# Routing slots computed ahead of the gates' softmax, low gathers split in two, and eight expert weight blocks cast ahead instead of seven

## The chip, the cores and the metric

One Trainium2 chip, all 8 cores, one program on each. A core takes 1024 of the 8192 tokens of the second half of the layer. The metric is the device time of the slowest core in microseconds. A core has TensorE (PE), VectorE (DVE), ScalarE (ACT), GpSimd (POOL), SyncE (SP) and 16 DMA engines, which move what POOL and SP issue.

## The reference, cut to what matters

A layer of linear attention and a mixture of experts, on 8192 tokens of 2048 features:

```
x = layernorm(x + attention(x) @ Wo.T)
h = x @ down_w + down_b                               # 2048 -> 1024
logits = x @ router_w + router_b - 1e-7 * cost        # 8 experts
topv, topi = top_k(softmax(logits), 2)
gate = softmax(topv)
out = sum over k of gate[k] * expert[topi[k]](h)      # gelu(gelu(h) @ w1 + b1) @ w2 + b2
out = out + 0.1 * shared(h)                           # the same form, 1024 wide
out = out @ up_w + up_b + gelu(x) @ core_w + core_b
x = layernorm(x + out)
```

The eight experts have 1024, 2048, 3072, 4096, 1024, 2048, 3072 and 4096 hidden features, w1 is 1024 x hidden and w2 hidden x 1024. All inputs are f32.

## The kernel before

**Stages, in PE's order.** Keys, values and the attention state (to 196 us of the profiled execution); queries and heads (to 265); the output projection Wo in 32 tiles, `n` 0 to 31 (to about 390); `down_tile(d)`, 16 tiles of h, with the router between them; the shared expert's first GEMM, 16 tiles (to 489); the experts; the shared expert's second GEMM, the combination of the experts' rows, and the up projection (`last_stage`). Matmuls are in bf16 with f32 sums.

**Experts.** They are cut into 20 groups of 1024 hidden features, `GROUPS`, in the order of experts 3, 2, 1, 0, 4, 5, 6, 7. Group g has two weight blocks of 1024 x 1024: `EX0 + 2*g` (w1) and `EX0 + 2*g + 1` (w2). Tiles of the transposition of the residual and of the core GEMM (`x2b @ core_w`) are done between the groups.

**Weights and the queue of POOL.** Every weight lies in HBM in f32 and is cast to bf16 by the DMA that loads it. A block is four DMAs, each reading 1 MB and writing 512 KB. POOL issues them all, in one fixed order. In the first half of the program that is a list written out in `gpsimd(e)`; from the experts on it is `RING`, a plan of loads by half blocks (two DMAs each), each with the semaphore value that tells that PE has left the place in SBUF. Each place is loaded again as soon as PE has left it. The chip's scatters and gathers with indices (indirect DMA) are in POOL's order as well. SP issues the other transfers: inputs, residuals, rows of the experts in (`rows_in`) and out (`rows_out`), and the results.

**Casting ahead.** For the blocks in `CAST` (w2 of groups 13 to 19) POOL copies f32 weights to a bf16 scratch `wb` in HBM early in the program (`cast`, four DMAs a block, 1 MB read and 512 KB written each). Later their load reads 512 KB of bf16 for each DMA in place of 1 MB of f32. The copies are issued in four parts, `CAST_PARTS`: three blocks behind the first two Wo blocks; one between the third Wo block (`block("S", WO[2], ...)`) and the fourth (`block("B0", WO[3], ...)`); two behind the fourth; one (L1889) between `ring(RING[0:3])` and `ring(RING[3:6])`, which is when the down projection has begun. Behind `ring(RING[3:6])` POOL waits for the flag and the slots, and issues the 16 scatters.

**Routing.** On DVE a chain of small operations (`chain`, each waits for the one before): the logits' two largest, masks, the counts `M9` and `cM` (`s_m9`); PE sums them to positions in each expert's list with two matmuls behind `down_tile(11)` (`s_pos`); `pr`, `p1` and ACT's exponentials are the softmax; `slt` are the two slots of each token (`s_slot`); `flg` tells whether an expert's list has overflown (`s_flag`), which it does not with these inputs. POOL waits for `s_flag`, reads `flg`, waits for `s_slot`, and scatters 8 x 2 tiles of rows of gelu(h) to `xg` by slot. A tile of rows, `grow(ti)`, is made by PE's transposes and a copy of ACT or DVE; those of `ti` 4 to 7 come with the first tiles of the shared expert. When all scatters have landed (`s_scat` 256) SP reads the first expert's rows back (`ms<-xg`) and PE transposes them (L585).

**The end.** Each token has a low and a high slot. When all rows but those of the last expert are out, POOL gathers the low rows of the 8 tiles (`rB<-yd,slt`), which the last expert can't hold; when all are out, the high rows of tiles 0 to 3 (`ms<-yd,slt`); then come three of the four half blocks of the up projection (`rC`, `rC`, `rE`, two DMAs each), the high rows of tiles 4 to 7, each when DVE has combined a tile of the first four (`combine`, L173), and the last half block (`rE`). The up projection's PE order is `nu` 0 to 31; with tokens' tiles 0 to 3 first, `nu` 0 to 3 need the first half block, 4 to 7 the second, 8 to 11 the third and 12 to 15 the fourth.

Of the kernel before, what the change touches and what calls it, by code (L numbers as in the profile page):

```python
# [12 lines left out]
ALU = mybir.AluOpType  # L13
AX = mybir.AxisListType
# [14 lines left out]
ORDER = [3, 2, 1, 0, 4, 5, 6, 7]  # L29
BASE = [sum(CAP[f] for f in ORDER[:ORDER.index(e)]) for e in range(NE)]  # L30
MAIN = sum(CAP)
# [10 lines left out]
EX0 = 17  # L42
# [11 lines left out]

CAST = [EX0 + 2 * g + 1 for g in range(13, 20)]
CAST_PARTS = [CAST[0:3], CAST[3:4], CAST[4:6], CAST[6:7]]

# [92 lines left out]
def mm(e, o, lt, r, a, z, skip=False):  # L154
    return e.matmul(o, lt, r, start=a, stop=z, skip_group_check=skip)  # L155
# [6 lines left out]
def tt(e, o, a, b, op):  # L162
    return e.tensor_tensor(o, a, b, op)  # L163


def ts(e, o, a, s1, s2, o1, o2=None):
    if o2 is None:
        return e.tensor_scalar(o, a, s1, None, o1)  # L168
    return e.tensor_scalar(o, a, s1, s2, o1, o2)  # L169
# [6 lines left out]
def build_nc():  # L176
# [16 lines left out]
    yd = nc.dram_tensor("yd", [ROWS, L], F32, kind="Internal")  # L193
    wb = nc.dram_tensor("wb", [len(CAST), 2, 128, 4096], BF16, kind="Internal")

    stx = contextlib.ExitStack()

    def sb(name, shape, dt):
        return stx.enter_context(nc.sbuf_tensor(name, list(shape), dt))

    def sem(name):
        return stx.enter_context(nc.semaphore(name))

    bank = [stx.enter_context(nc.psum_tensor(f"bk{i}", [128, 512], F32))
            for i in range(8)]
# [36 lines left out]
    flg = sb("flg", (128, 1), I32)  # L242
# [8 lines left out]
    capc = cf[:, 336:344]  # L251
# [12 lines left out]
    def msl(a, n=512):  # L264
        return ms[:, a:a + n]
# [8 lines left out]
    t1 = [msl(1024), msl(1536)]  # L274
# [48 lines left out]
    def x2b(th, oc):  # L323
        return slot[f"B{1 - th}"][:, oc * 512:(oc + 1) * 512]
# [40 lines left out]
    def glo(ti):  # L365
        return rB[:, ti * 1024:(ti + 1) * 1024]
# [38 lines left out]
    def wbq(blk, q):  # L405
        return wb.ap()[CAST.index(blk), q // 2, :,
                       (q % 2) * 2048:(q % 2) * 2048 + 2048]
# [21 lines left out]
    RING, GELU = ring_plan()  # L429
    HALF, CORE_W = {}, {}  # L430
    for kind, what, place, _free in RING:
# [3 lines left out]
        else:  # L435
# [12 lines left out]
    s_glo = [sem(f"low_in{i}") for i in range(2)]  # L448
# [21 lines left out]
    s_g, s_gra, s_rx = sem("gelu_h"), sem("row_act"), sem("route_exp")  # L470
    s_lg, s_grd, s_r = sem("logits_t"), sem("row_dve"), sem("route")
    s_pr, s_te, s_m9, s_p1 = (sem("route_pr"), sem("route_te"), sem("route_m9"),
                              sem("route_p1"))
    s_slot, s_flag, s_wc = sem("slots"), sem("flag"), sem("wc")
# [20 lines left out]
    f_ld = s_ld["A0"]  # L495
    f_zero, n_cast = s_cast, 16 * 4 * len(CAST)
    f_t, f_a, f_b = s_k, s_v, s_kv
# [54 lines left out]
    def rt(i):  # L552
        return ms[:, 5120 + i * 64:5184 + i * 64]

    def r3(a):
        return a.rearrange("p (t e) -> p t e", e=8)
# [4 lines left out]
    lg, e1, mk1, lg2, mk2, wk_, pr, Mf = [rt(i) for i in range(8)]  # L561
# [5 lines left out]
    sm = ms[:, 5728:5736]  # L567
    p1 = ms[:, 5736:5744]
    t_e = ms[:, 5744:5752]
    sf = ms[:, 5752:5768]  # L570
    lt = ms[:, 6000:6008]
    ov = ms[:, 5768:5776]
    ovm = ms[:, 5776:5777]
# [5 lines left out]
    def tensor(e):  # L579
        def wait_load(p):  # L580
            e.wait_ge(p[0], p[1])
# [90 lines left out]
        for n in range(32):  # L672
            th, f = n // 16, n % 16
# [40 lines left out]
        for n in range(32):  # L714
            th, oc = n // 16, n % 16
# [39 lines left out]
        def down_tile(d):  # L755
            th, lc = DOWN[d]
            e.wait_ge(s_g, d - 2)
            wait_load(DN[lc // 4][lc % 4])
            for jc in range(16):
                if d == 8:  # L760
                    e.wait_ge(s_xb, 17 + jc)
                a = (lc % 4) * 2048 + jc * 128
                t = mm(e, bank[d % 3][:], slot[DS[lc // 4]][:, a:a + 128],
                       x2b(th, jc), jc == 0, jc == 15)
            t.then_inc(s_dn, 1)
# [49 lines left out]
        down_tile(10)  # L815
        grow_tile(2)
        grow_tile(3)
        down_tile(11)

        e.wait_ge(s_lg, 2)  # L820
        e.wait_ge(s_m9, 1)
        mm(e, bank[3][:, 0:72], oneb, cM, True, False)
        mm(e, bank[3][:, 0:72], trib, M9, False, True).then_inc(s_pos, 1)
        for d in range(12, 16):
            down_tile(d)


        for z in range(16):
            th, hc = z // 8, z % 8
# [208 lines left out]
        reg = e.value_load(flg[0:1, 0:1])  # L1038
        with e.If(reg < 1):
            last_stage(dict(emptied))  # L1040
        reg = e.value_load(flg[0:1, 0:1])
# [212 lines left out]
    def vector(e):  # L1254
# [54 lines left out]
        for n in range(32):  # L1309
            th, f = n // 16, n % 16  # L1310
# [63 lines left out]
        for n in range(32):  # L1374
            th, oc = n // 16, n % 16
# [49 lines left out]
        def chain(make, signal=s_r):  # L1425
            nonlocal done, nr
            e.wait_ge(*done)
            if signal is s_r:
                nr += 1
                done = (s_r, nr)  # L1430
            else:
                done = (signal, 1)
            make().then_inc(signal, 1)
# [4 lines left out]
        def red(o, a, op):  # L1438
            return e.tensor_reduce(o, r3(a), AX.X, op)
# [22 lines left out]
        chain(lambda: e.tensor_copy(cM, cMf))  # L1462
        chain(lambda: e.memset(M9, 0.0))
        chain(lambda: e.tensor_copy(M9[:, 0:64], Mf), s_m9)
        e.wait_ge(s_rx, 1)
        chain(lambda: red(sm, pr, ALU.add))
        chain(lambda: e.reciprocal(sm, sm))
        e.wait_ge(s_rx, 2)
        chain(lambda: tt(e, p1, t_e, sm, ALU.mult))
        chain(lambda: tt(e, p1, p1, sm, ALU.subtract), s_p1)  # L1470
        e.wait_ge(s_pos, 1)
        chain(lambda: tt(e, sl, bank[3][:, 0:72], sbase, ALU.add))
        chain(lambda: tt(e, ov, bank[3][:, 64:72], capc, ALU.subtract))
        chain(lambda: tt(e, ge, sl[:, 0:64], capb, ALU.is_ge))
        chain(lambda: tt(e, ge, ge, dlt, ALU.mult))
        chain(lambda: tt(e, sl[:, 0:64], sl[:, 0:64], ge, ALU.add))
# [4 lines left out]
        chain(lambda: tt(e, lt, sf[:, 0:8], sf[:, 8:16], ALU.is_lt))  # L1481
        chain(lambda: tt(e, slt[:, 0:8], sf[:, 0:8], sf[:, 8:16], ALU.min))
        chain(lambda: tt(e, slt[:, 8:16], sf[:, 0:8], sf[:, 8:16], ALU.max), s_slot)
        chain(lambda: e.tensor_reduce(ovm, ov, AX.X, ALU.max))
        chain(lambda: ts(e, ovm, ovm, 0.0, None, ALU.max))
        chain(lambda: e.tensor_copy(flg[:], ovm), s_flag)
        e.wait_ge(s_rx, 3)
        chain(lambda: ts(e, sm, t_e, 1.0, None, ALU.add))
        chain(lambda: e.reciprocal(sm, sm))
# [70 lines left out]
        for gi, (ex, g) in enumerate(GROUPS):  # L1560
# [9 lines left out]
            for i in range(2 * n):  # L1570
# [3 lines left out]
                src = bank[3 + nm % 3][0:m, :]  # L1574
# [18 lines left out]
        reg = e.value_load(flg[0:1, 0:1])  # L1593
# [60 lines left out]
        for nu in range(33):  # L1654
            if nu < 32:
                ti, oq = up_at(nu)
# [10 lines left out]
            if nu:  # L1667
                ti, oq = up_at(nu - 1)
# [3 lines left out]
            if nu > 1:  # L1672
                ti, oq = up_at(nu - 2)
# [148 lines left out]
    def gpsimd(e):  # L1822
# [28 lines left out]
        block("E", WO[1], WO0 + 1)  # L1851
        cast(CAST_PARTS[0])
        e.wait_ge(s_q, 20)
        block("S", WO[2], WO0 + 2)
        cast(CAST_PARTS[1])
        e.wait_ge(s_hn, 16)
        e.wait_ge(s_kv, 16)
        block("B0", WO[3], WO0 + 3)
        cast(CAST_PARTS[2])
        e.wait_ge(s_w, 16)  # L1860
# [6 lines left out]
        def ring(loads):  # L1867
            for kind, what, place, free in loads:
                e.wait_ge(FREE[free[0]], free[1])
                if kind == "core":  # L1870
                    w, ld = CORE_W[what]
                    e.dma_start(two(w), wsrc(CO0 + what // 4,
                                             what % 4)).then_inc(ld[0], 16)
                    continue
                w, ld = HALF[what]
                if what[0] in CAST:
                    e.wait_ge(s_cast, n_cast)
                for q in range(2):
                    if what[0] in CAST:
                        e.dma_start(w[:, q * 2048:(q + 1) * 2048],  # L1880
                                    wbq(what[0], 2 * what[1] + q)
                                    ).then_inc(ld[q][0], 16)
                    else:
                        e.dma_start(two(w[:, q * 2048:(q + 1) * 2048]),  # L1884
                                    wsrc(what[0], 2 * what[1] + q)
                                    ).then_inc(ld[q][0], 16)

        ring(RING[0:3])
        cast(CAST_PARTS[3])  # L1889
        ring(RING[3:6])  # L1890
# [3 lines left out]
        reg = e.value_load(flg[0:1, 0:1])  # L1894
# [27 lines left out]
        def gather(signal, dst, src, i):  # L1922
            e.indirect_dma_start(
                dst, None, src, bass.IndirectOffsetOnAxis(
                    ap=slt[:, i:i + 1], axis=0)).then_inc(signal, 16)

        def gather_low(src, th):
            for ti in range(4 * th, 4 * th + 4):
                gather(s_glo[th], glo(ti), src, ti)

        def gather_high(src, th):
            for ti in range(4 * th, 4 * th + 4):
# [6 lines left out]
            e.wait_ge(s_ys[i], NYL[i])  # L1939
        reg = e.value_load(flg[0:1, 0:1])  # L1940
        with e.If(reg < 1):
            gather_low(yd.ap()[0:BASE[ORDER[-1]], :], 0)
            gather_low(yd.ap()[0:BASE[ORDER[-1]], :], 1)
        reg = e.value_load(flg[0:1, 0:1])
        with e.If(reg > 0):
            over_gpsimd(e)
# [1 line left out]
            e.wait_ge(s_ys[i], NYS[i])  # L1948
        reg = e.value_load(flg[0:1, 0:1])
        with e.If(reg > 0):  # L1950
            gather_low(yd.ap(), 0)
            gather_high(yd.ap(), 0)
            gather_low(yd.ap(), 1)
        reg = e.value_load(flg[0:1, 0:1])
        with e.If(reg < 1):
            gather_high(yd.ap()[0:MAIN, :], 0)
        ring(RING[-4:-1])
        reg = e.value_load(flg[0:1, 0:1])
        with e.If(reg > 0):
            gather_high(yd.ap(), 1)  # L1960
        reg = e.value_load(flg[0:1, 0:1])
# [205 lines left out]
```

## Time and profile before

| | us |
|---|---|
| median of 3 runs (two of them 1135.16 and 1137.96, the third 1263.17) | 1137.96 |
| the profiled execution | 1135.93 |
| its span on the slowest core, core 6 | 1134.3 |
| spans of cores 0 to 3 | 1133.0, 1132.9, 1128.1, 1124.5 |
| spans of cores 4 to 7 | 1134.0, 1134.1, 1134.3, 1134.0 |
| PE busy in it | 1026.3 (90%) |
| DVE, ACT, POOL busy | 428.7, 278.1, 229.9 |

The profiled execution lasts 1.6 us more than its longest span. One run in three took 1263 us, far above the two others; the comparison goes by those. All times below are from the start of core 6's span. PE's busy share is an average over stages: in some PE is the last to be ready, in others the DMA is, and the rows below are to tell them apart.

### The profile page before, as it was taken

The numbers are of one execution on the slowest core, as the hardware profiler recorded it, in microseconds if no ns is written. First come the engines' busy times: TensorE is split into PE (matmuls) and PEld (weight loads), VectorE is DVE, ScalarE is ACT, GpSimd is POOL, SyncE is SP. The second block draws the span as 40 slices with busy tenths as digits, with TensorE's granted clock in tenths as the row PEclk, the third lists the DMA queues.
The fourth block names the chain that finished last, engine by engine and source line by source line (L and its number), as shares of the span: only waits on it lengthen the run. The fifth ranks groups of instructions, "written<-read, shape, count | busy, mean of one in ns | idle before, by whom it ended". The sixth has DMA issues, their size and how long they took to land.

```text
span 1134.3 us, 19393 instructions; the slowest of 8 cores (1124.5 to 1134.3 us)
## 1 busy us (share of the span) xinstructions
PE 1026.3 (90%) x7056; PEld 590.7 (52%) x7130; DVE 428.7 (38%) x673; ACT 278.1 (25%) x488; POOL 229.9 (20%) x320
## 2 busy tenths in 40 slices
PE   5899999998989999978899889988998988899895
PEld 2344444443434435446678666553666776664342
DVE  0333343645669883115421212132121221122595
ACT  0110033442232354327321111101111111112225
POOL 8110220102012210621222212111211222243100
PEclk9999999999999999989999989999998998999898
DMA  9999999999999999799999999999999999999919
GB/s 147 171 182 166 169 198 133 164 160 197 186 118 131 153 136 125 181 191 165 169 175 172 173 177 172 193 208 168 201 165 217 201 215 215 219 198 285 201 56 247
DMA packets 95782, 201.42 MB, mean 178 GB/s; under 512 B 7089, under 2 KB 11953, under 8 KB 95682
## 3 DMA queue, kind: packets, MB, share of 16 engines
q0 software_dynamic: 77248, 161.50, 88.6%
q1 hardware_dynamic: 18434, 38.58, 11.6%
q8 instruction: 64, 1.05, 0.4%
q14 instruction: 36, 0.29, 0.1%
HBM read 306.74 MB, written 42.21 MB: 308 GB/s over the span
## 4 chain that ended last, share of the span: by engine, by line
PE 61%; DMA 29%; issue 3%; DVE 3%; POOL 2%; ACT 1%; ACTq 0%; POOLq 0%; DVEq 0%; SPq 0%
PE bk L155 59%; DMA rC<-wts 12%; DMA rE<-wts 7%; DMA rA<-x 3%; DMA rS<-wts 3%; DMA ms<-yd,slt 1%; PE bk L870 1%; DMA ms<-xg 1%; DMA xg<-rC,slt 1%; DMA yd<-ms 1%; ACT ms L159 1%; POOL xg L1911 1%; DVE rA L1542 0%; DVE ms L169 0%; DVE rC L163 0%
## 5 line engine op out<-in xcount | busy, mean ns | idle before, releaser
L159 ACT ACTIVATE rC<-bk,sml 128x192 bf16<-128x192 f32 (+3 forms) x160 | 76.8, 481 | 398.1 <-PE bk L155 398.1
L155 PE MATMUL bk<-rC 128*128 128x512 bf16 (+5 forms) x856 | 144.1, 327 | 19.0 <-DMA rC<-wts 18.0
L155 PE MATMUL bk<-rD,rB 128*128 128x128 bf16 x2048 | 122.4, 222 | 10.5 <-DMA rD<-wts 8.4
L155 PEld LDWEIGHTS bk<-rD,rB 128*128 128x128 bf16 x2048 | 119.3, 100 | 16.5 <-issue 15.0
L155 PEld LDWEIGHTS bk<-rC 128*128 128x128 bf16 (+1 forms) x864 | 83.2, 102 | 75.5 <-issue 35.8
L163 DVE TENSOR_TENSOR rA<-rA,bk 128x512 f32<-128x512 f32 x64 | 43.6, 682 | 193.4 <-PE bk L155 193.2
L155 PE MATMUL bk<-rC,rE 128*128 128x192 bf16 (+3 forms) x605 | 86.0, 301 | 9.3 <-DMA rE<-wts 9.2
L155 PE MATMUL bk<-rE,rC 128*128 128x512 bf16 (+1 forms) x349 | 79.3, 380 | 5.0 <-DMA rE<-wts 2.7
L155 PE MATMUL bk<-rD,rA 128*128 128x512 bf16 x250 | 61.6, 395 | 16.9 <-DMA rA<-x 16.6
L155 PEld LDWEIGHTS bk<-rC,rE 128*128 128x128 bf16 x608 | 56.9, 100 | 35.9 <-issue 11.8
L1884 POOL DMA_DIRECT2D rC<-wts x56 | 40.1, 726 | 145.9 <-PE bk L155 144.8
L159 ACT ACTIVATE ms<-ms 128x512 f32<-128x512 f32 (+2 forms) x51 | 30.8, 606 | 117.7 <-DVE ms L168 77.9
L155 PE MATMUL bk<-rC,rS 128*128 128x512 bf16 (+4 forms) x317 | 54.6, 330 | 5.2 <-DMA rS<-wts 5.0
L1582 DVE COPY ms<-bk 128x512 f32<-128x512 f32 (+1 forms) x44 | 30.3, 689 | 76.3 <-PE bk L155 76.3
L155 PE MATMUL bk<-rA 128*128 128x512 bf16 x250 | 58.7, 379 | 0.3
L155 PE MATMUL bk<-rE,rA 128*128 128x512 bf16 x251 | 58.6, 379 | 0.4
L155 PEld LDWEIGHTS bk<-rE,rC 128*128 128x128 bf16 (+1 forms) x360 | 34.7, 100 | 46.3 <-issue 9.5
L163 DVE TENSOR_TENSOR ms<-ms,bk 128x512 f32<-128x512 f32 (+1 forms) x52 | 35.6, 685 | 60.5 <-PE bk L155 60.4
L1884 POOL DMA_DIRECT2D rE<-wts x50 | 35.8, 724 | 98.5 <-PE bk L155 97.1
L155 PEld LDWEIGHTS bk<-rD,rA 128*128 128x128 bf16 x256 | 25.0, 101 | 47.8 <-issue 23.2
L155 PE MATMUL bk<-rC,rD 128*128 128x512 bf16 (+1 forms) x219 | 47.3, 366 | 1.6 <-DVE rC L163 1.1
L1534 DVE COPY rC<-bk 128x1024 bf16<-128x1024 bf16 (+1 forms) x22 | 12.8, 615 | 93.7 <-PE bk L585 93.7
(154 smaller groups left out, 1292.8 us busy)
## 6 DMA issues: line engine op xcount, KB each, us to landing
rC<-wts POOLq DMA_DIRECT2D x64, 512.0 KB, 25.5
rE<-wts POOLq DMA_DIRECT2D x62, 512.0 KB, 26.2
rD<-wts POOLq DMA_DIRECT2D x32, 512.0 KB, 23.7
rS<-wts POOLq DMA_DIRECT2D x32, 512.0 KB, 30.0
wb<-wts POOLq DMA_DIRECT2D x28, 512.0 KB, 61.8
rA<-x POOLq DMA_DIRECT2D x16, 512.0 KB, 47.6
rA<-x SPq DMA_DIRECT2D x8, 1024.0 KB, 31.6
yd<-ms SPq DMA_DIRECT2D x16, 512.0 KB, 9.3
```

What stands on the lines that cost most here:

```text
L155: return e.matmul(o, lt, r, start=a, stop=z, skip_group_check=skip)
L159: return e.activation(o, i, f, **kw)
L163: return e.tensor_tensor(o, a, b, op)
L870: t = e.transpose(bank[bks[k]][:, j * 128:(j + 1) * 128], y1(th, 4 * q + j)[:, k * 128:(k + 1) * 128], idf)
L1534: e.tensor_copy(dst, src).then_inc(s_xc, 1)
L1582: e.tensor_copy(dst, src).then_inc(s_ye, 1)
L1884: e.dma_start(two(w[:, q * 2048:(q + 1) * 2048]), wsrc(what[0], 2 * what[1] + q)).then_inc(ld[q][0], 16)
L1911: e.indirect_dma_start(xg.ap(), bass.IndirectOffsetOnAxis(ap=slt[:, k * 8 + ti:k * 8 + ti + 1], axis=0), grow(ti), None).then_inc(s_scat, 16)
```

## The change

Four edits.

1. `CAST` begins with group 12, so eight blocks are copied ahead; the four parts hold 3, 0, 3 and 2 blocks. No copy is issued between the third and the fourth Wo block; one more is issued behind the fourth and one more at L1889.
2. PE's two matmuls for the positions come ahead of `down_tile(11)`.
3. On DVE the flag and the slots come ahead of the softmax, and the flag ahead of the slots.
4. Low gathers are issued for tiles 0 to 5 at the old place; those of tiles 6 and 7 behind the first two half blocks of the up projection.

```
-CAST = [EX0 + 2 * g + 1 for g in range(13, 20)]
-CAST_PARTS = [CAST[0:3], CAST[3:4], CAST[4:6], CAST[6:7]]
+CAST = [EX0 + 2 * g + 1 for g in range(12, 20)]
+CAST_PARTS = [CAST[0:3], CAST[3:3], CAST[3:6], CAST[6:8]]
...
         grow_tile(3)
-        down_tile(11)
         e.wait_ge(s_lg, 2)
         e.wait_ge(s_m9, 1)
         mm(e, bank[3][:, 0:72], oneb, cM, True, False)
         mm(e, bank[3][:, 0:72], trib, M9, False, True).then_inc(s_pos, 1)
+        down_tile(11)
...
         chain(lambda: e.tensor_copy(M9[:, 0:64], Mf), s_m9)
-        e.wait_ge(s_rx, 1)
-        (softmax: sm, p1, s_p1)
         e.wait_ge(s_pos, 1)
+        (flag: ov, ovm, flg, s_flag)
         (slots: sl ... slt, s_slot)
-        (flag)
+        e.wait_ge(s_rx, 1)
+        (softmax)
         e.wait_ge(s_rx, 3)
...
         with e.If(reg < 1):
-            gather_low(yd.ap()[0:BASE[ORDER[-1]], :], 0)
-            gather_low(yd.ap()[0:BASE[ORDER[-1]], :], 1)
+            gather_low(yd.ap()[0:BASE[ORDER[-1]], :], 0, 6)
...
             gather_high(yd.ap()[0:MAIN, :], 0)
-        ring(RING[-4:-1])
+        ring(RING[-4:-2])
+        reg = e.value_load(flg[0:1, 0:1])
+        with e.If(reg < 1):
+            gather_low(yd.ap()[0:MAIN, :], 6, 8)
+        ring(RING[-2:-1])
```

In parentheses stand operations that only move.

## Rows read from the trace of the kernel before

**Rows 1.** The page: the chain that ended last, shares by engine.

```profile
PE 61%; DMA 29%; issue 3%; DVE 3%; POOL 2%; ACT 1%; ACTq 0%; POOLq 0%; DVEq 0%; SPq 0%
```

**Rows 2.** Windows: us, busy (instructions) by engine, PE clock, DMA share, GB/s.

```profile
440.00:470.00 30.00, 29.84 (x175) 15.12 (x177) 8.50 (x41) 13.87 (x20) 12.81 (x14) 1.00 0.68 138
480.00:1000.00 520.00, 459.42 (x4238) 326.18 (x4258) 119.39 (x190) 100.91 (x206) 108.12 (x158) 0.96 1.06 189
```

**Rows 3.** Timeline of POOL, 395 to 480 us: start, us, instruction, idle before.

```profile
445.95 1.42 POOL L1884 DMA_DIRECT2D rD<-wts  x2 [21.54 <-PE bk L155]
455.64 1.06 POOL L1911 DMA_INDIRECT xg<-ms,slt  x1 [8.27 <-issue]
...
476.41 0.96 POOL L1911 DMA_INDIRECT xg<-rC,slt  x1 [0.30 <-issue]
```

**Rows 4.** Timeline of SP around 485 us.

```profile
485.06 11.25 SPq L2008 DMA_DIRECT2D ms<-xg  x6
```

**Rows 5.** Tile ms, POOL, 393 to 395 us: starts and landing.

```profile
L1884 POOL DMA_DIRECT2D ms<-wts x2: 707/719/731, 393.7 to 394.4; - x2
...
DMA to landing us min/median/max: 16.8/17.9/19.0
```

**Rows 6.** Tile wb, POOL, 395 to 398 us: the four copies issued at L1889.

```profile
L1831 POOL DMA_DIRECT2D wb<-wts x4: 721/722/724, 395.1 to 397.1; - x4
...
DMA to landing us min/median/max: 23.8/30.8/37.8
```

**Rows 7.** Tile rS and tile rC, POOL, 808 to 823 us: group 12's w2.

```profile
L1884 POOL DMA_DIRECT2D rS<-wts x2: 706/716/725, 808.1 to 808.8; - x2
...
DMA to landing us min/median/max: 30.9/32.2/33.4
...
L1884 POOL DMA_DIRECT2D rC<-wts x2: 706/716/725, 820.9 to 821.6; - x2
...
DMA to landing us min/median/max: 25.1/26.1/27.1
```

**Rows 8.** Tile wb, POOL, 993 to 1003 us: loads of a block cast ahead.

```profile
L1880 POOL DMA_DIRECT2D rE<-wb x2: 553/557/561, 993.6 to 994.2; - x2
...
DMA to landing us min/median/max: 15.8/16.1/16.3
...
L1880 POOL DMA_DIRECT2D rE<-wb x2: 536/536/536, 1001.8 to 1002.4; - x2
...
DMA to landing us min/median/max: 9.9/10.7/11.5
```

**Rows 9.** Timeline of DVE, 425 to 455 us: counts (s_m9) and flag (s_flag).

```profile
441.27 0.19 DVE L1464 CAST ms<-ms 128x64 bf16<-128x64 f32 x1
...
453.46 0.15 DVE L1486 CAST flg<-ms 128x1 int32<-128x1 f32 x1
```

**Rows 10.** Timeline of PE: position matmuls, first transposes of the experts' rows.

```profile
445.23 0.23 PE L155 MATMUL bk<-ms,sml 128*128 128x72 bf16 x2
...
493.75 1.01 PE L585 MATMUL bk<-sml,ms 128*128 128x128 bf16 x8 [5.07 <-DMA ms<-xg]
```

**Rows 11.** Timeline of PE, the up projection's start and its fourth half block.

```profile
1058.08 16.42 PE L155 MATMUL bk<-rC 128*128 128x512 bf16 x62 [4.39 <-DMA rC<-wts]
...
1081.64 3.61 PE L155 MATMUL bk<-rE,rC 128*128 128x512 bf16 x15 [0.23 <-DMA rE<-wts]
```

**Rows 12.** Window behind that start, columns as in rows 2.

```profile
1058.00:1062.00 4.00, 3.92 (x10) 1.44 (x10) 0.62 (x1) 1.60 (x2) 0.00 (x0) 0.50 1.06 172
```

**Rows 13.** Tile rE, POOL, 1055 to 1056 us: the up projection's last load.

```profile
L1884 POOL DMA_DIRECT2D rE<-wts x2: 787/796/805, 1054.6 to 1055.4; - x2
...
DMA to landing us min/median/max: 24.4/25.3/26.1
```

**Rows 14.** Tile rB, POOL, 1010 to 1021 us: the eight low gathers.

```profile
L1923 POOL DMA_INDIRECT rB<-yd,slt x8: 937/939/1006, 1011.0 to 1019.8; - x8
...
DMA to landing us min/median/max: 14.7/19.2/23.9
```

More of the change, by code:

```diff
@@ L1464, in vector @@
         chain(lambda: e.tensor_copy(M9[:, 0:64], Mf), s_m9)
-        e.wait_ge(s_rx, 1)
[L1466 to L1470, printed above, removed]
         e.wait_ge(s_pos, 1)
+        chain(lambda: tt(e, ov, bank[3][:, 64:72], capc, ALU.subtract))
+        chain(lambda: e.tensor_reduce(ovm, ov, AX.X, ALU.max))
+        chain(lambda: ts(e, ovm, ovm, 0.0, None, ALU.max))
+        chain(lambda: e.tensor_copy(flg[:], ovm), s_flag)
         chain(lambda: tt(e, sl, bank[3][:, 0:72], sbase, ALU.add))
-        chain(lambda: tt(e, ov, bank[3][:, 64:72], capc, ALU.subtract))
         chain(lambda: tt(e, ge, sl[:, 0:64], capb, ALU.is_ge))
@@ L1483, in vector @@
         chain(lambda: tt(e, slt[:, 8:16], sf[:, 0:8], sf[:, 8:16], ALU.max), s_slot)
-        chain(lambda: e.tensor_reduce(ovm, ov, AX.X, ALU.max))
-        chain(lambda: ts(e, ovm, ovm, 0.0, None, ALU.max))
-        chain(lambda: e.tensor_copy(flg[:], ovm), s_flag)
+        e.wait_ge(s_rx, 1)
+        chain(lambda: red(sm, pr, ALU.add))
+        chain(lambda: e.reciprocal(sm, sm))
+        e.wait_ge(s_rx, 2)
+        chain(lambda: tt(e, p1, t_e, sm, ALU.mult))
+        chain(lambda: tt(e, p1, p1, sm, ALU.subtract), s_p1)
         e.wait_ge(s_rx, 3)
@@ L1925, in gather, with gather_low @@
                     ap=slt[:, i:i + 1], axis=0)).then_inc(signal, 16)
-        def gather_low(src, th):
-            for ti in range(4 * th, 4 * th + 4):
-                gather(s_glo[th], glo(ti), src, ti)
+        def gather_low(src, t0, t1):
+            for ti in range(t0, t1):
+                gather(s_glo[ti // 4], glo(ti), src, ti)
         def gather_high(src, th):
@@ L1950, in gpsimd @@
         with e.If(reg > 0):
-            gather_low(yd.ap(), 0)
+            gather_low(yd.ap(), 0, 8)
             gather_high(yd.ap(), 0)
-            gather_low(yd.ap(), 1)
         reg = e.value_load(flg[0:1, 0:1])
```

## The prediction

> **What bounds the kernel now.** I read the chain that ended last first: PE holds 61% of it and transfers 29% [rows 1], so PE's busy share of 90% does not settle the matter. The DMA windows come next: from 480 to 1000 us the 16 DMA engines are busy throughout, share 1.06 (packets overlap a little, so 1.0 and above is full) [rows 2]. POOL's loads in that stretch land 25 to 33 us after issue [rows 7], where one near its end, behind a shorter line, takes 9.9 [rows 8]. So POOL issues early enough, and the transfers stand in line. The sum of DMA work sets the pace there, and PE's waits only show it. From 440 to 470 us the share is 0.68: 0.32 x 30 = **9.6 us** in which the engines had nothing to do [rows 2]. The page's slices show no other of that size ahead of the last load.
>
> The line is served in order. The two `ms` loads go out by 394.4 and the second lands at 394.4 + 19.0 = 413.4 [rows 5]; the four copies behind them go out by 397.1 and the last lands at 397.1 + 37.8 = 434.9 [rows 6]. The last scatter leaves POOL at 476.4 [rows 3] and SP's reads, which wait for all scatters, start at 485.1 [rows 4]. Scatters, copies and POOL's loads share this line.
>
> The Trainium skill (DMA: Bandwidth & Descriptors, Queues, rings and completion order) says that each DMA engine consumes one row's ring in order. The landings above agree with it.
>
> **Edit 1, one more block cast ahead.** Six blocks are copied in the first half before and after the edit, only in another order: one of them moves from before the fourth Wo block to behind it. The line is full there and no PE wait of that stretch is for a transfer on this core, so I take this move at nothing; if it were not covered, the fourth Wo block would be the one to gain, which lands earlier. What counts is L1889: eight copies in place of four. Price of four: 434.9 - 413.4 = **21.5 us** of the line [rows 5, 6]. Lower bound: a plain load's rate, from rows 7 (839.0 to 848.7 for three steps, 3.2 each), 13 us for four.
>
> What the copies give back is group 12's w2. Its four loads land at 808.1 + 30.9 = 839.0, 842.2, 846.0 and 821.6 + 27.1 = 848.7: 3.2 us each, 12.9 for four [rows 7]. Four loads from `wb` land at 1009.4, 1010.5, 1011.7 and 1013.9: 1.5 us each, 6.0 for four [rows 8]. Gain **6.9 us**.
>
> So the line carries 21.5 - 6.9 = 14.6 us more work. The hole of 9.6 us takes part of it, since with eight copies in front the line holds work right through 440 to 470. Remainder **5.0 us** of later end of the DMA stream.
>
> The Trainium skill (HBM Reference, Specifications (TRN2)) gives a core about 358 GB/s when both cores of a pair stream. A copy moves 1.57 MB through HBM, so four would take 17.6 us by it, and the remainder would be an estimated 1 us. The rows' 21.5 us stands in the sum.
>
> **Edits 2 and 3, earlier slots.** PE's position matmuls start at 445.2 [rows 10]. Ahead of `down_tile(11)` they start some 3.5 us earlier (16 matmuls of 0.22); the counts they wait for are there at 441.27 + 0.19 = 441.5 [rows 9], when PE comes to them at about 441.8, so I charge PE nothing. A slip of some tenths there is hidden, as PE idles 5.07 us before the first transposes [rows 10]. The flag is set at 453.6 [rows 9] and comes four chained operations behind the positions, 0.3 us each: about 443.5; the slots twelve later, 447.5. The softmax follows, with ACT's exponentials done meanwhile; its users are far off. POOL is held by the rD load until 447.4 [rows 3], then reads the flag; before, 455.6 - 453.6 = 2.0 us passed to the first scatter. So the first scatter goes out near 449.5, 6 us earlier. Now POOL issues without a break from 455.6 to 477.4, a scatter each 0.96 + 0.30 us [rows 3]. Issued sooner, the second eight come to tiles that the shared expert's first matmuls have yet to free, so the last goes out between 0 and 6 us earlier; I take the middle, **3 us**. By itself this would bring the rows 3 us earlier and take 3 of PE's 5.07 us.
>
> But the scatters now stand behind the second block's copies. The line at 440 to 470 is later by 21.5 us less the hole of 9.6: all scatters land at 485.1 + 21.5 - 9.6 = **497.0**. The earlier issue is worth nothing then, since the line holds work from before. First transposes: 493.75 + 11.9 = 505.7, and PE, done with the shared expert at 493.75 - 5.07 = 488.7, waits 17 us in place of 5. This does not add to the 5.0 us: PE and the line are both 11.9 us late behind it, the line stays full, every load goes out when PE leaves its place, and the line gets 6.9 us back at group 12. At the end of the experts both are 5.0 us late.
>
> **Edit 4, the split.** The eight low gathers land from 1011.0 + 14.7 = 1025.7 to 1019.8 + 23.9 = 1043.7 (the two ends with their own starts), seven steps, 2.6 us each [rows 14]; two less ahead of the up projection's loads is 5 us. PE waits 4.39 us for the first of them [rows 11], and with its clock at 0.50, the lower level (1.2 GHz), from 1058 to 1062 [rows 12] it loses some 2.5 us more. Both go. But the total ahead of the fourth half block is the same, and that lands at 1055.4 + 26.1 = 1081.5 against PE's start on it at 1081.64, an idle of 0.23 us [rows 11, 13]. PE, 4.4 + 2.5 us earlier at `nu` 0, comes to `nu` 8 and 12 too early: it waits there for what it saved (5 to 7 us), and the low clock follows that wait. So the split moves the wait and gives nothing; I add **2.5 us** for the low clock, as the wait before was spent with the loss already in the time up to 1081.6.
>
> The two gathers behind the second half block cost POOL some 4 us of issue, while its loads there stand more than 17 us in line: nothing.
>
> **Sum.** The fourth half block lands 5.0 us later, the low clock behind it costs 2.5: +7.5 us on the profiled 1135.93, 1143.4. The runs' median is 2.0 above the profiled execution and their lowest 0.8 below, so I take **1143.5**.
>
> **Rivals.**
>
> *The copies are cheap* (0.2). If four copies behind each other cost what loads do, 13 us, the sum of the line is 13 - 9.6 - 6.9 = -3.5, the scatters land 3.4 us late, and with the low clock unchanged the time is 1132 to 1135. For it: a copy reads no more than a load does, and rows 6 are one place on one core. Against it: they are the same instructions in the same place.
>
> *The split pays* (0.1). If the fourth half block has room (its transfers might be delayed by a single slow ring, and not by the sum), PE keeps its 4.4 + 2.5 us: 1135.9 + 5.0 - 6.9 = 1134. Against it: 26 us from issue to landing [rows 13].
>
> *PE stays late* (0.15), the slower side. The stream can give 6.9 us back only if PE's places come free early enough. If behind the later rows PE itself is the last to be ready, in the experts' stretch with the turns and the core GEMM, the 11.9 us stay: 1135.9 + 11.9 + 2.5 = 1150, and with the copies a quarter dearer, 27 us, 1156. It decides where the loads' time from issue to landing falls under some 10 us between 500 and 1000; rows 7 have 25 to 33, which speaks against it.
>
> *The change does not do what it says* (0.05): PE meets the position matmuls before the counts are there, or POOL's wait for the flag is not what held it; slots no earlier. As the copies hide the slots anyway, the time is that of the forecast.
>
> **How the numbers follow.** Forecast 0.5 with 0.05 of the last case, 1139 to 1148. The faster-leaning two, 0.3, reach from 1130 to 1136; the slower one 1148 to 1156. The range for 8 in 10: 1130 to 1151. A difference of 2% (23 us), about what a measurement of this kernel can tell from none, is out of reach of nearly all of it: faster 0.02 (1113 or less would need all gains and no cost), slower 0.03 (1161: the copies at 27 us, nothing given back, and the low clock more often), within 0.95.
>
> **What would show it.** In the profile after: 32 copies, the last landing near 457; SP's first read of rows at 497 in place of 485; PE's idle before the first transposes near 17 us; the DMA share of 440 to 470 at 1.0; group 12's four w2 loads in 6 to 7 us; no wait at the first half block of the up projection, and 5 us or more at the third and fourth. The prediction is wrong if the scatters pass the copies, if the DMA share in 480 to 1000 falls below 1, or if the end of the last load is not later than 1081.5.

## Result and the profile after

| | before | after |
|---|---|---|
| median of the timed runs, us | 1137.28 | 1143.62 |
| the profiled execution, us | 1135.93 | 1144.3 |
| longest span, us | 1134.3 (core 6) | 1142.7 (core 4) |
| shortest span, us | 1124.5 (core 3) | 1127.2 (core 7) |
| ratio of the times, 95% interval | | 1.0044 [1.0031, 1.0058] |

The change costs 0.44%, which is 5.0 us (3.5 to 6.6) of 1137.3. The forecast was 1143.5, 7.5 us above the profiled execution of before. The two medians differ by 6.3 us; disturbed runs are left out of the ratio and not of these medians, so the ratio counts. That the median of after, 1143.62, stands beside the forecast of 1143.5 is luck: the forecast has a larger cost on a lower start.

The rows of after are core 4's, those of before are core 6's, as these were the slowest of their executions. Where one core could mislead, I give the other cores as well.

The chain of waits hardly moved: one point from PE to transfers, against [rows 1].

```profile
PE 60%; DMA 30%; issue 3%; DVE 2%; POOL 2%; ACT 2%; ACTq 0%; POOLq 0%; DVEq 0%; SPq 0%
```

Windows of after, with the columns of [rows 2]. The hole is gone: share 1.03 from 440 to 470 where it was 0.68. In the mean of the eight cores it is 1.03 against 0.64; before, the hole was 8.1 to 12.9 us by core, 10.8 in the mean. PE's busy time from 480 to 1000 is 8.3 us less, and that is its late start at the experts.

```profile
440.00:470.00 30.00, 29.84 (x175) 15.06 (x177) 9.12 (x44) 14.37 (x20) 14.73 (x16) 1.00 1.03 138
480.00:1000.00 520.00, 451.12 (x4205) 322.19 (x4225) 118.29 (x188) 101.43 (x207) 107.40 (x158) 0.97 1.06 191
```

The timeline of POOL. Eight copies go out where [rows 6] had four. The first scatter leaves at 449.8 and the last at 473.9, against 455.6 and 476.4 in [rows 3].

```profile
396.52 5.47 POOL L1831 DMA_DIRECT2D wb<-wts  x8
...
447.40 1.43 POOL L1884 DMA_DIRECT2D rD<-wts  x2 [21.59 <-PE bk L155]
449.80 1.05 POOL L1911 DMA_INDIRECT xg<-ms,slt  x1 [0.97 <-issue]
...
473.89 0.96 POOL L1911 DMA_INDIRECT xg<-rC,slt  x1 [0.30 <-issue]
```

Two answers by tile, the `ms` loads ahead of the copies and the copies: starts, then time from issue to landing. The second `ms` load lands at 395.8 + 22.6 = 418.4, the last copy at 401.2 + 55.7 = 456.9. So eight copies take 38.5 us of the line, 4.8 each. [Rows 5, 6] gave 21.5 for four, 5.4 each. The profiled core was the dearest there. The same reading on all eight cores of before gives 12.9 to 21.5 us for four, 18.1 in the mean. On the five cores of after whose landings are recorded, eight take 35.7 to 39.4, 38.3 in the mean, so the second four cost 20.2.

```profile
L1884 POOL DMA_DIRECT2D ms<-wts x2: 716/720/725, 395.1 to 395.8; - x2
...
DMA to landing us min/median/max: 18.6/20.6/22.6
...
L1831 POOL DMA_DIRECT2D wb<-wts x8: 726/734/752, 396.5 to 401.2; - x8
...
DMA to landing us min/median/max: 24.8/40.6/55.7
```

The chain in order of time, its step at the last scatter: start, us, what. Issued 2.5 us earlier than before, the scatter takes 21.3 us to land where it took 8.7 [rows 3, 4].

```profile
473.89 21.31 DMA xg<-rC,slt
```

The timelines of SP and PE. The rows are read at 495.3 (485.1 in [rows 4]), and PE stands idle for 13.3 us before the first transposes (5.07 in [rows 10]).

```profile
495.32 10.83 SPq L2010 DMA_DIRECT2D ms<-xg  x6
...
443.18 0.23 PE L155 MATMUL bk<-ms,sml 128*128 128x72 bf16 x2
503.35 1.01 PE L585 MATMUL bk<-sml,ms 128*128 128x128 bf16 x8 [13.27 <-DMA ms<-xg]
```

On this chain all eight cores agree. SP's first read of the rows is at 483.6 in the mean of the cores before and 493.4 after. Before, cores 4 to 7 waited 4.1 to 5.8 us ahead of these transposes and cores 0 to 3 waited 1.5 or less. After, each of the eight waits 11.8 to 14.6, and the transposes start 9.2 us later in the mean.

Group 12's w2 in an answer by tile: the last load from HBM's f32 lands at 811.7 + 32.6 = 844.3, the last of the four from `wb` at 830.3 + 20.9 = 851.3. That is 7.0 us for four, against 12.9 in [rows 7].

```profile
L1884 POOL DMA_DIRECT2D rE<-wts x2: 703/714/725, 811.0 to 811.7; - x2
...
DMA to landing us min/median/max: 29.7/31.2/32.6
...
L1880 POOL DMA_DIRECT2D rC<-wb x2: 531/531/531, 829.8 to 830.3; - x2
...
DMA to landing us min/median/max: 19.7/20.3/20.9
```

The up projection, PE's timeline on the profiled core 4. At the first half block PE no longer waits for a transfer (4.39 us in [rows 11]) but 2.66 us for DVE. At the third it waits 3.52 for the load.

```profile
1062.55 13.77 PE L155 MATMUL bk<-rC 128*128 128x512 bf16 x62 [2.66 <-DVE rC L168]
1079.84 13.65 PE L155 MATMUL bk<-rE,rC 128*128 128x512 bf16 x47 [3.52 <-DMA rE<-wts]
```

Windows around that second wait: in the first window the granted clock is 0.61, and from 1082 to 1086, with PE busy without a break, it is 0.54, near the lower level (1.2 GHz). [Rows 12] had 0.50 behind the wait at the first half block. On this core the loss has moved by 20 us and is still there.

```profile
1078.00:1082.00 4.00, 2.16 (x6) 0.80 (x7) 0.00 (x0) 0.00 (x0) 0.00 (x0) 0.61 0.94 169
1082.00:1086.00 4.00, 4.00 (x12) 1.40 (x11) 1.29 (x2) 0.00 (x0) 0.00 (x0) 0.54 0.26 59
```

Core 4 is not typical here. On the seven other cores of after PE waits 1.9 to 4.9 us for the load at the fourth half block; only core 5 has a wait at the third too (1.9). None but core 4 waits for DVE at the first; they wait 0.8 to 1.0 for ACT. PE's timeline on core 3:

```profile
1076.89 7.07 PE L155 MATMUL bk<-rE,rC 128*128 128x512 bf16 x32
1088.19 5.29 PE L155 MATMUL bk<-rE,rC 128*128 128x512 bf16 x16 [4.23 <-DMA rE<-wts]
```

The last load by tile: it lands at 1060.1 + 29.6 = 1089.7, where [rows 13] had 1081.5. That is two cores against each other. Core by core, on the four for which both landings are recorded, it is 7.5 us later on core 4 (1082.2 before), 6.0 on core 5, 2.6 on core 6 (1084.1 after) and 5.9 earlier on core 7, whose span is the shortest.

```profile
L1884 POOL DMA_DIRECT2D rE<-wts x2: 783/800/816, 1059.4 to 1060.1; - x2
...
DMA to landing us min/median/max: 27.9/28.8/29.6
```

### The profile page after: what moved, and what is told of

Same layout as the page of the kernel before. It is cut to its first block, busy times and chain, and to the rows that moved or that the text cites. A ratio compares the mean times of both kernels' runs of the same rounds, so it can differ in the third digit from the quotient of the medians.

```text
span 1142.7 us, 19402 instructions; the slowest of 8 cores (1127.2 to 1142.7 us)
## 1 busy us (share of the span) xinstructions
PE 1021.6 (89%) x7056; PEld 588.7 (52%) x7130; DVE 428.9 (38%) x673; ACT 278.2 (24%) x488; POOL 231.3 (20%) x324
## 4 chain that ended last, share of the span: by engine, by line
PE 60%; DMA 30%; issue 3%; DVE 2%; POOL 2%; ACT 2%; ACTq 0%; POOLq 0%; DVEq 0%; SPq 0%
PE bk L155 58%; DMA rC<-wts 9%; DMA rS<-wts 5%; DMA rE<-wts 5%; DMA rA<-x 3%; DMA rD<-wts 3%; DMA xg<-rC,slt 2%; DMA rE<-wb 2%; PE bk L870 1%; DMA ms<-xg 1%; DMA yd<-ms 1%; ACT ms L159 1%; POOL xg L1911 1%; DVE rA L1542 0%; DVE ms L169 0%
## 5 line engine op out<-in xcount | busy, mean ns | idle before, releaser
L155 PE MATMUL bk<-rC 128*128 128x512 bf16 (+5 forms) x856 | 142.0, 326 | 19.3 <-DMA rC<-wts 15.6
L155 PE MATMUL bk<-rE,rC 128*128 128x512 bf16 (+1 forms) x349 | 82.2, 389 | 11.8 <-DMA rE<-wts 7.5
L155 PE MATMUL bk<-rC,rE 128*128 128x192 bf16 (+3 forms) x605 | 82.3, 293 | 7.4 <-DMA rE<-wts 7.2
L1534 DVE COPY rC<-bk 128x1024 bf16<-128x1024 bf16 (+1 forms) x22 | 12.8, 614 | 99.7 <-PE bk L585 99.7
```

Of the source, the lines that this page charges most:

```text
L1534: e.tensor_copy(dst, src).then_inc(s_xc, 1)
```

## Experiments

Each edit alone first, then the block count on either side, then the place of the copies, then the tail. The theory under test is the line's sum. All were timed in five rounds beside the kernel before. The first four kernels (each edit alone, and the change with seven blocks) shared runs of it with a median of 1136.40 us; the next three (copies behind, nine and six blocks) 1136.74; the last two (the tail, and the slots again) 1142.62. Microseconds of a difference are the ratio times that median.

**Eight blocks alone** (edit 1). The diff against before:

```
-CAST = [EX0 + 2 * g + 1 for g in range(13, 20)]
-CAST_PARTS = [CAST[0:3], CAST[3:4], CAST[4:6], CAST[6:7]]
+CAST = [EX0 + 2 * g + 1 for g in range(12, 20)]
+CAST_PARTS = [CAST[0:3], CAST[3:3], CAST[3:6], CAST[6:8]]
```

> Edit 1 alone, on the kernel before. Theory (one line of transfers, end set by the sum of its work): four more copies at the beginning of the down projection cost some 21 us of the line, the hole takes 9.6, group 12's loads give back 7: +5 us, and the whole change's +6 to +7 is nearly all this edit's. The scatters go out as before, first at 455, but land at about 495, and the first transposes start near 503 on the slowest core. Rival (the cost comes from the gathers split or the slots, not from the copies): no difference from before, or a gain.

Measured 1144.22 us, ratio 1.0052 [1.0036, 1.0068], +5.9 us. The whole change has 1.0044, and the two intervals overlap: edit 1 by itself costs as much as the whole change. In POOL's and PE's timelines (core 2) the first scatter is as late as in [rows 3], and PE waits 16.6 us for the rows.

```profile
456.17 1.06 POOL L1911 DMA_INDIRECT xg<-ms,slt  x1 [8.26 <-issue]
...
505.80 1.01 PE L585 MATMUL bk<-sml,ms 128*128 128x128 bf16 x8 [16.57 <-DMA ms<-xg]
```

**Earlier slots alone** (edits 2 and 3, seven blocks as before). The diff against before, with the softmax's operations in parentheses:

```
-        down_tile(11)
         ...positions...
+        down_tile(11)
...
         e.wait_ge(s_pos, 1)
+        (flag), (slots)
+        e.wait_ge(s_rx, 1)
+        (softmax)
```

> Edits 2 and 3 alone, seven blocks copied in the old places. Theory: first scatter 6 us earlier (449 to 450), last 3 us earlier; with no extra copies in the line the rows land 3 us earlier, PE waits 2 us in place of 5, and the loads behind the scatters go out 3 to 4 us earlier too: -3 us, 1133 to 1134. Rival (the late part of the program is bound by the sum of the DMA work alone, whose start the slots don't move): 0.

Measured 1132.15 us, ratio 0.996 [0.9945, 0.9974], **4.5 us faster**. Run again on another chip:

> The kernel of slots_only once more, for comparison with slots_tail on the same chip: 1132, ratio 0.996 to the kernel before.

Measured 1137.79 against 1142.62, ratio 0.9953 [0.9935, 0.9971]. The gain is a result of its own, and this kernel beats both. SP's and PE's timelines on core 6 (the core of [rows 4, 10]): the rows are read 7.2 us earlier and PE starts on them at 489.4, without a wait, where it started at 493.75. In the mean of the eight cores the rows are read 4.3 us earlier and PE starts 3.1 us earlier. The window on core 6 shows what the line gets from it: the earlier scatters fill the larger part of the hole, share 0.87 where [rows 2] had 0.68.

```profile
477.87 13.13 SPq L2008 DMA_DIRECT2D ms<-xg  x6
...
489.42 0.95 PE L585 MATMUL bk<-sml,ms 128*128 128x128 bf16 x16
...
440.00:470.00 30.00, 29.98 (x177) 15.05 (x176) 8.19 (x40) 13.73 (x19) 15.36 (x17) 1.00 0.87 169
```

In the mean of the cores the share from 440 to 490 leaves 5.6 us idle, where before it left 11.0. The 5.4 us of idle time that were filled are near the gain of 4.5 (3.0 to 6.2). So the rival, that the slots do not move a sum, is out, and the sum itself explains the gain: work that leaves earlier fills idle time of the line. No core waits more than 0.4 us for the rows, where cores 4 to 7 waited 4.1 to 5.8. PE's earlier start by 3.1 us would explain nearly as much, and no run separates the two. The prediction had 3 us for this "by itself".

**The split alone** (edit 4). The diff against before:

```
-            gather_low(yd.ap()[0:BASE[ORDER[-1]], :], 0)
-            gather_low(yd.ap()[0:BASE[ORDER[-1]], :], 1)
+            gather_low(yd.ap()[0:BASE[ORDER[-1]], :], 0, 6)
...
-        ring(RING[-4:-1])
+        ring(RING[-4:-2])
+        reg = e.value_load(flg[0:1, 0:1])
+        with e.If(reg < 1):
+            gather_low(yd.ap()[0:MAIN, :], 6, 8)
+        ring(RING[-2:-1])
```

> Edit 4 alone. Theory of the prediction: the wait of 4.4 us at the first half block of the up projection is gone, one of 5 to 7 us comes at the third and fourth, and the time is between 0 and +2.5 us. Rival (the last load has room): -4 to -7 us.

Measured 1137.96, ratio 1.0014 [1.0001, 1.0027], +1.6 us. The rival that the split pays is out. Core by core before, PE waited for the first half block on five cores (2.2 to 4.6 us) and for a later one on four (0.2 to 3.7). With the split, it waits for the first on two (2.2 and 2.6) and for a later one on all eight (0.6 to 4.6). In the mean per core the wait at the first fell from 2.4 to 0.6 us and that at the later ones rose from 0.9 to 3.4. So the wait moved; 5 us or more, as expected, it was nowhere. PE's timeline on the profiled core 0, with 2.61 us at the first half block, 0.43 at the third and 3.98 at the fourth:

```profile
1055.66 15.63 PE L155 MATMUL bk<-rC 128*128 128x512 bf16 x64 [2.61 <-DMA rC<-wts]
1071.72 7.07 PE L155 MATMUL bk<-rE,rC 128*128 128x512 bf16 x32 [0.43 <-DMA rE<-wts]
1082.77 5.30 PE L155 MATMUL bk<-rE,rC 128*128 128x512 bf16 x16 [3.98 <-DMA rE<-wts]
```

The windows (core 0) show that last wait and the clock behind it, 0.62; the 16 matmuls take 5.30 us where 16 at full clock take 3.62. The same windows hold something not expected: the DMA share is 0.12 in the four microseconds in which PE waits for a load. The load's last bytes are outstanding while the engines are nearly idle. It is so before as well (core 6: share 0.13 from 1078 to 1082, landing 1081.5) and in after (core 4: 0.09 from 1086 to 1090, landing 1089.7). What the rival named as its reason, transfers held up by something other than the sum, is thus there to be seen; the gain that it promised is not.

```profile
1078.00:1082.00 4.00, 0.79 (x4) 0.17 (x2) 4.00 (x5) 0.00 (x0) 0.00 (x0) 1.00 0.12 23
1082.00:1086.00 4.00, 3.23 (x8) 1.19 (x9) 0.70 (x2) 0.00 (x0) 0.00 (x0) 0.62 0.00 1
```

**The change with seven blocks.** The diff against after:

```
-CAST = [EX0 + 2 * g + 1 for g in range(12, 20)]
-CAST_PARTS = [CAST[0:3], CAST[3:3], CAST[3:6], CAST[6:8]]
+CAST = [EX0 + 2 * g + 1 for g in range(13, 20)]
+CAST_PARTS = [CAST[0:3], CAST[3:3], CAST[3:6], CAST[6:7]]
```

> The changed kernel with seven blocks copied (3, 0, 3 and 1), so edits 2 to 4 and the move of one block behind the fourth output block. Theory: the sum of slots_only and split_only, -3 to 0 us against the kernel before, some 7 to 10 us faster than the changed kernel; scatters land near 481, and the move by itself costs nothing. Rival (eight blocks are not the cost): as slow as the changed kernel, +6 us.

Measured 1133.55, ratio 0.9979 [0.9962, 0.9996], -2.4 us. Three things follow. One block is worth +7.4 us (4.9 to 9.9) between this kernel and the change (1.0044 - 0.9979). Against the earlier slots alone it is 2.1 us slower: the split's 1.6, and 0.5 for the block that moved from before to behind the fourth Wo block, which is nothing that can be told from zero. And the slots with the split gain 2.4 us with seven blocks and 0.9 with eight (1.0044 against 1.0052). These two differ by less than their error, so the times alone do not show that eight blocks hide the slots. The rows do: they are read 4.3 us earlier by the slots alone with seven blocks, and 1.3 earlier with eight (493.4 in after, 494.7 in eight blocks alone, means of eight cores). The window on core 7 shows that a hole is still open.

```profile
440.00:470.00 30.00, 28.67 (x160) 13.81 (x159) 8.91 (x45) 12.70 (x19) 12.77 (x14) 1.00 0.73 163
```

**The second block's copies behind the scatters.** If late rows set the time, four copies moved behind the last scatter should mend it. If the line's sum does, they should cost more, as they no longer stand in the hole. The diff against after:

```
-CAST_PARTS = [CAST[0:3], CAST[3:3], CAST[3:6], CAST[6:8]]
+CAST_PARTS = [CAST[0:3], CAST[3:3], CAST[3:6], CAST[6:7]]
...
                 ring(RING[7:8])
+                cast(CAST[7:8])
```

> The changed kernel with the eighth block's four copies issued behind the last scatter, not ahead of them. Theory (the end is set by the sum of the line's work): the scatters land near 481 and the first transposes start near 490, 13 us sooner than in the changed kernel, and yet the time hardly falls: the copies stand ahead of the experts' loads, the line has a hole of some 4 to 6 us again ahead of the scatters, so +4 to +12 us against the kernel before, about that of the changed kernel or a few us more. Rival (the changed kernel is slow because the experts' rows come late): -2 us against the kernel before, some 8 us faster than the changed one.

Measured 1152.11, ratio 1.0126 [1.01, 1.0152], +14.3 us, and 9.3 (6 to 13) above the change itself. This is the experiment that decides between the line's sum and the late rows. POOL's, SP's and PE's timelines (core 5): the rows are read at 477.8, where core 5 read them at 483.4 before, and PE meets them at 489.2 without a wait. No core waits more than 0.3 us. The kernel is slower all the same.

```profile
475.36 2.79 POOL L1831 DMA_DIRECT2D wb<-wts  x4
...
477.84 12.37 SPq L2011 DMA_DIRECT2D ms<-xg  x5
...
489.19 0.61 PE L585 MATMUL bk<-sml,ms 128*128 128x128 bf16 x8
```

The window 440 to 470 has its hole back, with a share of 0.91 (the earlier scatters fill a part). Between 520 and 1000 us PE's waits for transfers are larger, by the list of waits with us, times and longest: 19.4, 16.2 and 13.2 us, where after has 11.2, 15.6 and 7.1 for the same three.

```profile
440.00:470.00 30.00, 30.00 (x178) 15.11 (x177) 9.03 (x43) 13.66 (x19) 15.49 (x17) 1.00 0.91 173
...
PE bk L155 <- DMA rE<-wts: 19.4, 10, 4.5
PE bk L155 <- DMA rC<-wts: 16.2, 12, 2.7
PE bk L155 <- DMA rD<-wts: 13.2, 2, 8.9
```

In the mean of the eight cores the share from 440 to 490 leaves 5.6 us idle again, where after leaves none. That is about the lower end of the 9.3; what the rest is stays open. Against the change with seven blocks, the block behind the scatters costs 16.7 us (13 to 20), where ahead of them it cost 7.4. Its full price by the line is 13.3: four copies at 4.8, less the 5.9 that it gives back. The +14.3 lies above the +4 to +12 that was expected, with an interval (11.4 to 17.3) that reaches into it.

**Nine blocks.** No hole is left for a third block at L1889, so it should cost its full price less its gain, 19.3 to 21.5 less some 6. The diff against after:

```
+CAST = [EX0 + 2 * g + 1 for g in range(11, 20)]
+CAST_PARTS = [CAST[0:3], CAST[3:3], CAST[3:6], CAST[6:9]]
```

> The changed kernel with nine blocks copied (3, 0, 3 and 3). Theory: the hole is used up, so a further block costs its full 21.5 less 7: +14 to +15 us against the changed kernel, about +20 against the kernel before (ratio 1.018), scatters at about 517. Rival (each further block costs what the eighth did, +6): +12, ratio 1.011.

Measured 1150.81, ratio 1.0132 [1.0112, 1.0152], +15.0 us (12.7 to 17.3), 10.0 (7.2 to 12.8) above the change. The theory's +20 is out, and the rival's +12 lies just below the interval: the measured cost stands between the two, nearer to the rival. In the new order the eighth block costs 7.4 us and the ninth 10.0, which their errors do not tell apart. In the timelines of core 4 (after's core too) the rows are 17 us later than after's, 512.2 against 495.3, and PE waits 33 us for them.

```profile
512.24 2.48 SPq L2010 DMA_DIRECT2D ms<-xg  x4
...
521.20 1.01 PE L585 MATMUL bk<-sml,ms 128*128 128x128 bf16 x8 [33.24 <-DMA ms<-xg]
```

In the mean of the eight cores the rows are 20.6 us later. At the end the last load is only 5.1 us later than after's: 1066.3 + 28.5 = 1094.8 against 1089.7. On the four cores with both landings recorded it is 5.1 to 12.7 later, 8.2 in the mean.

```profile
L1884 POOL DMA_DIRECT2D rE<-wts x2: 788/800/812, 1065.5 to 1066.3; - x2
...
DMA to landing us min/median/max: 26.8/27.6/28.5
```

So between 512 and 1095 the line made good some 12 us, on core 4 and in the mean, where one block's lighter loads explain 6. What gave the rest stays open. PE's transfer waits there are smaller than after's (9.9 and 7.0 us for `rC` and `rE`, where after has 15.6 and 11.2), which fits a line that is early against a late PE, but no run was made to separate that.

**Six blocks**, in the old order. The other side of the same sum: the hole grows, and group 13's loads cost 6.9 us more. The diff against before:

```
-CAST = [EX0 + 2 * g + 1 for g in range(13, 20)]
-CAST_PARTS = [CAST[0:3], CAST[3:4], CAST[4:6], CAST[6:7]]
+CAST = [EX0 + 2 * g + 1 for g in range(14, 20)]
+CAST_PARTS = [CAST[0:3], CAST[3:4], CAST[4:6], CAST[6:6]]
```

> The kernel before with six blocks copied (3, 1, 2 and none at the down projection); group 13's second weights are loaded in f32. Theory: the seventh block's copies fall wholly into a line that would else stand idle, so leaving them out makes the hole some 31 us and gives the line nothing, while group 13's loads cost 7 us more: +4 to +7 us. Scatters land when they are issued, 480 to 483, so PE waits 0 to 2 us less at the first transposes. Rival (each block's copies cost 21 us of the line wherever they stand): -14 us.

Measured 1142.12, ratio 1.0055 [1.0034, 1.0076], +6.3 us: nearly all of the 6.9. The copies that it saves had been free, and the rival, a gain of 14 us without them, is out. Its windows (core 4) show them as idle engines, share 0.76 and 0.52: 10.8 and 14.4 us.

```profile
395.00:440.00 45.00, 43.47 (x249) 19.58 (x248) 32.20 (x41) 21.07 (x35) 2.85 (x4) 1.00 0.76 114
440.00:470.00 30.00, 30.00 (x178) 15.07 (x177) 8.47 (x40) 14.07 (x20) 12.94 (x15) 1.00 0.52 120
```

With six, seven and eight blocks in the old order of the slots the cost is +6.3, 0 and +5.9 us; with seven, eight and nine in the new order -2.4, +5.0 and +15.0. Of the counts tried, seven is the best in both. The turn from a gain of 6.3 to a cost of 5.9 in the old order is clear of the errors.

**A tail in another order.** If the fourth half block's late landing is what PE waits for, all four half blocks could come ahead of the late gathers. The diff against the earlier slots alone, in the order of POOL and of DVE, cut:

```
-        ring(RING[-4:-1])
+        ring(RING[-4:])
...
+            for ti in range(4, 8):
+                if ti > 5:
+                    gather(s_glo[1], glo(ti), yd.ap()[0:MAIN, :], ti)
+                e.wait_ge(s_cb, ti - 3)
+                gather(s_ghi[ti % 4], ghi(ti), yd.ap()[0:MAIN, :], 8 + ti)
...
-                if 9 <= nu < 13:
-                    combine(nu - 5)
+                if 12 <= nu < 16:
+                    combine(nu - 8)
```

> Slots early, seven blocks copied (3, 0, 3 and 1), and all four half blocks of the up projection ahead of the gathers of the last tiles: high rows 4 and 5, then low and high rows of 6 and of 7; DVE combines tiles 4 to 7 behind its sums 12 to 15 instead of 9 to 12. Theory: with the split the line's total ends in the fourth half block, which is needed at PE's tile 12, and so the wait only moves; here it ends in gathers that are needed at tile 16 only. PE has no wait over 1 us at its tiles 0, 4, 8 and 12, no low clock there, and the time is 3 to 6 us below slots_only: 1126 to 1129. Rival (DVE, which now combines beside the sums 12 to 15, becomes the last): 0 to +3 us against slots_only.

Measured 1138.81 against 1142.62, ratio 0.9961 [0.9936, 0.9986]; the earlier slots alone had 0.9953 beside it. The 3 to 6 us that were expected did not come; the rival's range, 0 to +3 us against the slots alone, holds the 0.9 measured. PE's timeline (core 3) has the 48 matmuls of the third half block's stretch at full clock and with no wait for a transfer, and in place of it waits of 1.60 and 1.16 us for DVE's combination.

```profile
1075.10 10.52 PE L155 MATMUL bk<-rE,rC 128*128 128x512 bf16 x48
1087.78 0.61 PE L155 MATMUL bk<-sml,ms 128*128 128x128 bf16 x8 [1.60 <-DVE ms L173]
...
1097.17 0.61 PE L155 MATMUL bk<-sml,ms 128*128 128x128 bf16 x8 [1.16 <-DVE ms L173]
```

## Why the prediction was right, and where not

**Edit 1: the mechanism holds, and its exact sum is partly luck.** Four more copies were put at 21.5 us, read on one core. In the mean of the cores the second four cost 20.2. The hole was put at 9.6 and is 10.8 in the mean. It was filled: the share went to 1.03, six blocks left it at 0.52, and the copies moved out of it cost 9.3 us more. The lighter loads took 7.0 us in place of 12.9, so they gave back 5.9 where the prediction had 6.9. With these figures the remainder would be 3.5 us, where the prediction had 5.0 and eight blocks alone cost 5.9 (4.1 to 7.7): the sum is good to some 2 us, not to tenths. The rival "the copies are cheap" asked for 13 us for four and a time of 1135 or less, and is out.

The prediction gave the Trainium skill (HBM Reference, Specifications (TRN2)) with some 358 GB/s for each core of a pair, which would make four copies an estimated 17.6 us. The trace of after has 19.3 us for four on core 4, 1.57 MB in 4.8 us, 327 GB/s, dearer than by the page. The eight cores of before, with 12.9 to 21.5 us for four, lie on either side of it.

**The late rows.** Scatters were to land at 497.0 and landed by 495.3; the transposes were to start at 505.7 and started at 503.4. PE's wait was put at 17 us and was 13.3. It was oversized by the copies' price (2.2) and because PE itself got to that point at 490.1, not 488.7. In the mean of the cores the rows are 9.8 us later, and 20.2 less 10.8 is 9.4. As predicted, this wait did not count in full. With the rows on time and the copies behind them the kernel is slower, so it is the line's sum and not the rows that sets the end. "PE stays late", a forecast of 1150 or more, did not come about with eight blocks: PE was 9.6 us late at the transposes, and the measured cost is 5.0.

**Edits 2 and 3.** The first scatter was put near 449.5 and left at 449.8; the last was put 3 us earlier and left 2.5 us earlier. That the copies hide this is what the rows show (4.3 us earlier with seven blocks, 1.3 with eight). Taken alone the slots were given 3 us by way of PE's wait and gained 4.5 (3.0 to 6.2). What the prediction did not name is that earlier scatters fill the hole themselves: 5.4 us of idle time in the mean went. So copies and scatters compete for the same idle time.

**Edit 4: the wait moved, and two of its sizes missed.** Alone the split costs 1.6 us (0.1 to 3.1). In after no core waits for a transfer at the first half block, and every core waits for one at the third or fourth, as predicted. But "5 us or more" **missed**: it is 1.9 to 4.2 us on seven cores, and 6.8 on core 5. And the low clock behind the wait, put at 2.5 us, costs less as a rule: the 16 matmuls behind the wait at the fourth half block take 5.3 us on cores 0, 3, 6 and 7, 6.3 on core 5, and 3.6, the full clock's time, on cores 1 and 2. That is 1.7 us on four cores, 2.7 on one and nothing on two.

On core 4 the wait is at the third, and the 47 matmuls behind it took 13.65 us, where 48 at full clock take 10.52 in the last experiment. There the low clock took the place of a wait: 32 matmuls at full clock take 7.07 us and would have ended at 1086.9, ahead of the fourth half block's landing at 1089.7. That reading rests on one timeline.

**The sum.** Forecast +7.5, measured +5.0 (3.5 to 6.6). The mis-sized part is what was added to the line's 5.0: the prediction had 2.5 us for the low clock, and all that the change has beside edit 1, slots and split, came to -0.9 us (-3.3 to 1.5; 1.0044 against 1.0052). How much of that is a smaller loss by the clock, and how much a rest of the slots' gain, no run separates. The last load's landing was put 5.0 us later. It came 7.5, 6.0 and 2.6 us later and 5.9 earlier on the four cores read, each of two single executions. The last matmul of the up projection came 6.2 us later in the mean of all eight.

**That the split and the clock cannot be priced more closely** is due to the cores: the spans of one execution differ by 10 to 15 us, as the table at the top shows, and the tail's waits differ from core to core by as much as the term in question.

## What to carry to other kernels

Work that is moved into an early stretch to relieve a full line of transfers is free only up to the idle time that the line has there. Measure that idle time on every core (here 8 to 13 us, room for two copies) and stop when it is full. Beyond it each copy costs 4.8 us and gives back 1.5. What stands behind the copies in the same line comes late as well, so a gain in issue time there is hidden; it would have filled some of the same idle time. Try the cheap reordering (here the slots, 4.5 us) without the addition before judging it. A wait at the end of a full line may only move when transfers are reordered, as with the split here. Read a wait on all cores before building on it: in the tail of after the profiled core was the exception.

## What the runs showed of the hardware

- A DMA from HBM to HBM with a cast, 1 MB read and 512 KB written, takes 4.8 to 5.4 us of the line on the profiled cores (before, 3.2 to 5.4 by core; after, 4.5 to 4.9). The same cast into SBUF takes 3.2 us [rows 7], and 512 KB of bf16 into SBUF 1.5 to 1.8 us. All cores were running.
- A scatter of 128 rows that is issued behind a full line lands 21.3 us after its issue, where behind a line with a hole it took 8.7.
- A last load can land some 4 us after the DMA engines have gone idle but for a share of 0.12 (the split alone; before 0.13, after 0.09). Which engine or packet it hung on was not tried.
- The ninth block cost 10 us (7.2 to 12.8) and not the 13 to 15 of the sum; the line made good 12 us, 6 of them unexplained, under a PE that was 33 us late. That stays open.
